# The eighth group of heads takes its own-segment products as narrow matmuls, with normalisation and sum two sub-steps later

## What was changed

Group 7 is handled as groups 0 to 6 are: four narrow products with the values stationary, the copy by ScalarE, the transposition by TensorE. Its copy and transposition stand in sub-step 2 of the next step, its normalisation in sub-step 3 (before: 1), the second sum of the pair in sub-step 4 (before: 2). The transposition of the sum, its copy and its difference move from sub-step 5 to 6; the output projection stays in 7.

```diff
--- before.py
+++ after.py
@@ -690,10 +690,7 @@
                     mm = nc.tensor.matmul(bank[:, at:at + 4 * VW], pr[:, 1, :],
                                           v_blk[:, i, k * HP + j, :, :].rearrange("p g w -> p (g w)"),
                                           start=True, stop=True)
-                    if n == 7:
-                        mm = nc.tensor.matmul(bank[:, at + 4 * VW:at + NG * VW], pr[:, 0, :],
-                                              v_own[:, u, i, k * HP + j, :], start=True, stop=True)
-                if t % 2 and n < 7:
+                if t % 2:
 
                     for h in range(4):
                         half, k = divmod(h, CH)
@@ -704,7 +701,7 @@
 
             def own_transposed(p, n):
 
-                pe.wait_ge(own_evac, 7 * p + n + 1)
+                pe.wait_ge(own_evac, 8 * p + n + 1)
                 nc.tensor.transpose(view(ps_o[n % 2][:, 4 * VW:4 * VW + 1], [(OW, 4), (1, HC)]),
                                     own_sb[:, n % 2, :], ident[:, :]).then_inc(own_back, 1)
 
@@ -725,10 +722,10 @@
                         project_v(p + 3)
                     if t == 4 and on(p):
                         maxima_transposed(p, 1)
-                    if t == 5 and on(p - 1):
-                        o_transposed(p - 1)
                     if t == 5 and on(p + 3):
                         project(p + 3, 1)
+                    if t == 6 and on(p - 1):
+                        o_transposed(p - 1)
                     if t == 7 and on(p - 1):
                         project_out(p - 1)
                     if t in (8, 9) and on(p - 2):
@@ -747,8 +744,8 @@
                         probs_times_v(p, u, t - 2)
                     if t < 2 and on(p - 1):
                         probs_times_v(p - 1, (u + 3) % RING, t + 14)
-                    if t == 0 and on(p - 1):
-                        own_transposed(p - 1, 6)
+                    if t in (0, 2) and on(p - 1):
+                        own_transposed(p - 1, 6 + t // 2)
                     if t >= 4 and t % 2 == 0 and on(p):
                         own_transposed(p, (t - 4) // 2)
                     if t == 3 and on(p + 3):
@@ -824,7 +821,7 @@
 
             def own_copy(p, n):
                 act.wait_ge(av_done, 16 * p + 2 * n + 2)
-                wait(act, own_back, 7 * p + n - 1)
+                wait(act, own_back, 8 * p + n - 1)
                 nc.scalar.activation(own_sb[:, n % 2, :], ps_o[n % 2][:, 512 - P:512],
                                      ACT.Copy).then_inc(own_evac, 1)
 
@@ -864,8 +861,8 @@
             def step(p, u):
                 for t in range(16):
 
-                    if t == 0 and on(p - 1):
-                        own_copy(p - 1, 6)
+                    if t in (0, 2) and on(p - 1):
+                        own_copy(p - 1, 6 + t // 2)
                     if t >= 4 and t % 2 == 0 and on(p):
                         own_copy(p, (t - 4) // 2)
                     if t == 4 and on(p):
@@ -1049,10 +1046,7 @@
 
             def normalise(p, n):
 
-                if n < 7:
-                    dve.wait_ge(own_back, 7 * p + n + 1)
-                else:
-                    dve.wait_ge(av_done, 16 * p + 2 * n + 2)
+                dve.wait_ge(own_back, 8 * p + n + 1)
                 i, jj = divmod(n, 4)
                 if jj == 0:
                     wait(dve, osum_done, 2 * p + i)
@@ -1178,11 +1172,11 @@
                         max_parts(p, 1)
                     if t in (0, 2) and on(p - 2):
                         s_low(p - 2, t // 2)
-                    if t == 1 and on(p - 1):
-                        normalise(p - 1, 6)
+                    if t in (1, 3) and on(p - 1):
+                        normalise(p - 1, 6 + t // 2)
                     if t == 3 and on(p + 4) and not (isinstance(p, int) and p == -4):
                         norm1_stats(p + 4, u)
-                    if t == 5 and on(p - 1):
+                    if t == 6 and on(p - 1):
                         dve.wait_ge(oT_evac, p)
                         low_part(flat(oT_lo[:, :, :]), ps_d[1][:, :], flat(oT_hi[:, :, :]), oT_split)
                     if t == 6 and on(p + 4) and not (isinstance(p, int) and p == -4):
@@ -1215,8 +1209,6 @@
                         normalise(p, (t - 5) // 2)
                     if on(p + 1):
                         maxima(p + 1, t)
-                    if t == 1 and on(p - 1):
-                        normalise(p - 1, 7)
 
             norm1_stats(0, 0)
             norm1(0, 0)
@@ -1314,7 +1306,7 @@
                         wait(pool, qkv_done, 3 * (p + 3))
                         nc.gpsimd.tensor_tensor(flat(h_lo), flat(h32), flat(h_hi).bitcast(F32),
                                                 ALU.subtract).then_inc(h_split, 1)
-                    if t == 2 and on(p - 1):
+                    if t == 4 and on(p - 1):
                         sum_groups(p - 1, 1)
                     if t == 3 and on(p - 1):
                         pool.wait_ge(res_loaded, 32 * p)
```

## The program it belongs to

```python
out = _attn(q, k, v)                       # own segment, 128 keys
dil_idx = jnp.arange(0, SEG, DIL)          # DIL = 4: 32 keys
kd, vd = k[:, :, :, dil_idx, :], v[:, :, :, dil_idx, :]
w = 1.0 / (2 * NN)                         # NN = 2
for off in range(1, NN + 1):
    for sign in (-1, 1):
        n = seg_ids + sign * off
        valid = (n >= 0) & (n < S)
        nc = jnp.clip(n, 0, S - 1)
        cross = _attn(q, kd[:, nc], vd[:, nc])
        out = out + jnp.where(valid[None, :, None, None, None], cross * w, 0.0)
return out @ Wo + bo
...
x = x + ga * attention(layernorm(x) * (1 + ca) + sa)
x = x + gb * experts(layernorm(x) * (1 + cb) + sb)
```

## The kernel as it stood

| | before |
|---|---|
| time, median of 3 (lowest to highest) | 2512.07 us (2509.1 to 2512.6) |
| the profiled execution: time, span | 2511.31 us, 2509.5 us |
| granted TensorE clock, mean | 0.979 |
| TensorE matmuls, weight loads: busy | 2440.9 us (97%), 2179.6 us (87%) |
| VectorE, ScalarE, GpSimd: busy | 84%, 66%, 49% |
| chain that ended last: TensorE, VectorE | 95%, 2% |

### One profiled run, no edit

The page is one execution under the profiler, slowest core; times in us unless marked ns, Lnnn a source line. Parts: engine busy times, 40 slices in busy tenths (PEclk is TensorE's granted clock), DMA queues, the critical chain, the costliest instruction groups (busy, mean ns, idle before and its releaser), DMA issues.

```text
span 2509.5 us, 69339 instructions
## 1 busy us (share of the span) xinstructions
PE 2440.9 (97%) x25064; PEld 2179.6 (87%) x25064; DVE 2109.3 (84%) x5471; ACT 1650.2 (66%) x3559; POOL 1226.6 (49%) x1233
## 2 busy tenths in 40 slices
PE   3899999999999999999999999999999999999997
PEld 3788898898898898898888889889889889889886
DVE  5668888888888888888888888888888888888884
ACT  4556666666666676676667666666666666666652
POOL 5344455455455455455455455445445545545432
PEclk8689999999999999999999999999999999999998
DMA  8535544544644654653653564564554464465410
GB/s 157 86 62 90 99 74 87 100 76 84 101 77 81 102 79 80 101 86 77 97 89 76 94 93 75 91 97 74 88 99 76 85 100 78 82 101 79 71 40 24
DMA packets 226866, 213.69 MB, mean 85 GB/s; under 512 B 47184, under 2 KB 217816, under 8 KB 226528
## 3 DMA queue, kind: packets, MB, share of 16 engines
q1 hardware_dynamic: 226528, 209.26, 49.4%
HBM read 80.90 MB, written 22.37 MB: 41 GB/s over the span
## 4 chain that ended last, share of the span: by engine, by line
PE 95%; DVE 2%; issue 1%; POOL 1%; SPq 1%; DMA 0%; ACT 0%; POOLq 0%; DVEq 0%; ACTq 0%
PE ps_o L690 18%; PE ps_d L474 14%; PE ps_d L475 12%; PE ps_d L476 12%; PE ps_o L701 6%; PE ps_s L670 5%; PE ps_m L651 5%; PE ps_m L653 5%; PE ps_s L672 5%; PE ps_d L614 3%; PE ps_d L554 3%; PE ps_o L708 2%; PE ps_o L694 2%; PE ps_d L606 2%; PE ps_d L585 1%; PE ps_d L520 1%
## 5 line engine op out<-in xcount | busy, mean ns | idle before, releaser
L1046 DVE TENSOR_REDUCE mx<-ps_m 128x16 f32<-128x512 f32 x1024 | 699.0, 684 | 50.2 <-PE ps_m L653 44.5
L822 ACT ACTIVATE probs<-ps_s 128x512 f32<-128x512 f32 x1024 | 592.7, 592 | 157.2 <-PE ps_s L672 154.1
L690 PE MATMUL ps_o<-v_blk,probs 128*128 128x68 f32 x4096 | 660.9, 279 | 1.7 <-DVE o_grp L1064 0.9
L690 PEld LDWEIGHTS ps_o<-v_blk,probs 128*128 128x128 f32 x4096 | 555.4, 194 | 2.4 <-issue 1.1
L651 PE MATMUL ps_m<-KS,QS 96*128 96x128 bf16 x2048 | 346.0, 222 | 24.4 <-ACT KD L804 18.7
L670 PE MATMUL ps_s<-QS,KS 106*128 106x128 bf16 x2048 | 349.3, 224 | 2.8 <-DVE KS L994 2.8
L1294 POOL TENSOR_TENSOR s_act<-s_act,wexp 128x512 f32<-128x512 f32 x128 | 133.5, 1043 | 442.3 <-DVE wexp L1129 281.9
L653 PE MATMUL ps_m<-KD,QS 96*128 96x128 bf16 x2048 | 341.6, 220 | 0.0
L672 PE MATMUL ps_s<-QS,KD 106*128 106x128 bf16 x2048 | 341.1, 220 | 0.0
L670 PEld LDWEIGHTS ps_s<-QS,KS 106*128 106x128 bf16 x2048 | 190.5, 100 | 95.7 <-issue 81.6
L1064 DVE TENSOR_TENSOR o_grp<-ps_o,rsum 128x320 f32<-128x320 f32 x512 | 251.7, 492 | 17.6
(11 more groups left out here) (139 smaller groups left out, 6545.2 us busy)
## 6 DMA issues: line engine op xcount, KB each, us to landing
KS<-parts SPq DMA_DIRECT2D x384, 128.0 KB, 4.7
QS<-parts SPq DMA_DIRECT2D x384, 128.0 KB, 6.2
gates<-g_scr SPq DMA_DIRECT2D x64, 384.0 KB, 3.7
v_dil<-v_scr SPq DMA_DIRECT2D x256, 68.0 KB
x_in<-in_L_attn_x_dram SPq DMA_DIRECT2D x64, 256.0 KB, 4.2
x_res<-in_L_attn_x_dram SPq DMA_DIRECT2D x64, 256.0 KB, 2.8
out_dram<-x_res SPq DMA_DIRECT2D x64, 256.0 KB, 4.6
QS<-mT SPq DMA_DIRECT2D x256, 20.0 KB
```

The source lines that it names most:

```text
L690: mm = nc.tensor.matmul(bank[:, at:at + 4 * VW], pr[:, 1, :], v_blk[:, i, k * HP + j, :, :].rearrange("p g w -> p (g w)"), start=True, sto ...
L822: nc.scalar.activation(probs[:, t % PROBS, :, :, :].rearrange("p k n q -> p (k n q)"), ps_s[t % 2][:, :], ACT.Exp).then_inc(exp_done, 1)
L1046: nc.vector.tensor_reduce(mx[:, i, j, :, :].rearrange("p k s -> p (k s)"), ps_m[t % 2][:, :].rearrange("p (s n) -> p s n", n=ND), AX_X, AL ...
```

## Timing with the edit

Change in run time: +1.3%.

The changed kernel takes 2545.1 us (median; 2542.7 to 2546.7), the kernel before 2512.3 us in the same comparison: a ratio of 1.0132, interval 1.012 to 1.0144. It is slower by 32.8 us, that is 0.51 us in each of the 64 pairs.

The account below looks back on a forecast made before the run. TensorE, busy 97% of the span, was taken as the bound. Per pair, 0.23 us saved against 0.4 us of standing still, times 64, gave 11 us slower: 2521 us, range 2496 to 2536.

Parts of the forecast that it names:

- the size of the standstill: TensorE before the output projection in sub-step 7: predicted to stand still some 0.4 us in each pair.
- the way through ScalarE and VectorE: Copy and difference between the summed output's transposition and the output projection: 0.60 + 0.69 us, estimated 1.5 us with hand-overs.
- work in between: TensorE's sub-step 6 work between the narrow products' end and the output projection: 1.11 us, where about 4 us lay before.
- the expert transpositions: TensorE transpositions following group 7's products: 0.58 us behind narrow ones against 0.48 behind wide ones, so 0.10 us more.
- The gain: Group 7's sub-steps on TensorE: 0.80 us removed, narrow passes, transposition and dearer expert transpositions added; net 0.23 us less a pair.
- The later sum: The pair's second sum on GpSimd, moved later: claimed to have room, done well ahead of sub-step 6.
- The strongest way to the other side: Hand-overs around the output projection cost next to nothing, wait 0.15 us or less: about 2503 us; chance of faster 0.24.

## Afterwards

### Why the prediction was right in direction and wrong in size

- **The main cause of the outcome.** TensorE stands still before each output projection, because the transposition of the summed output was moved one sub-step closer to it. With this move alone in the kernel before, the time was 2551.3 us (1.6% slower than before); with this move alone undone in the changed kernel it was 2507.2 us (0.2% faster than before). With the same matmuls and the same order, but the low part of the output left out so that the projection no longer waits for VectorE's difference, it was 2509.0 us. The prediction named this cause and said "slower"; its sum said 11 us (its forecast, 2521 us, lies 9 us above the kernel before) and measured were 33 us. The time, 2545.1 us, lies outside the range of 2496 to 2536.

- **The step that failed is the size of the standstill.** The prediction had the way through ScalarE and VectorE as 1.5 us against 1.11 us of work in between, 0.4 us left. Measured, the stretch around it (sub-steps 4 to 9) grew by 0.68 us a pair, which is 44 us in all and not 26. Two sizes were short. The way took 1.40 us from the transposition's end to the first weight load (0.61 on ScalarE, 0.70 on VectorE, 0.02 to 0.05 us for each hand-over), and then the first matmul took 0.39 us where one in a running stream adds 0.12: 1.67 us in all, 0.17 more than the 1.5. And the transposition, which now stands behind the narrow products, takes 0.60 us in place of 0.44, a price that the prediction had seen at the expert transpositions (0.58 against 0.48) and not carried over. 1.67 - 1.11 + 0.16 = 0.72 us, against 0.68 measured. With the projection not waiting for VectorE, 0.55 of the 0.68 us went and 0.13 stayed.

- **A part of the work in between was no cover.** Of the 1.11 us, 0.10 was the dearer start of the scores behind the narrow products (0.16 us where they take 0.06 behind a transposition). The transposition now stands between the two and takes that price over, so 1.01 us of work is left. The wait that the trace shows is 1.40 - 1.01 = 0.4 us (22.0 us in the 55 pairs between 300 and 2380 us). That this equals the prediction's 0.4 is luck: the prediction counted the new start of TensorE in it, and the 0.27 us of that start come on top.

- **The gain was right within 0.05 us.** The prediction had 0.23 us a pair from the removed wide products, net of the narrow ones, the transposition back and the dearer expert transpositions. Measured over sub-steps 0 to 3: -0.45, -0.05 and +0.34, of which 0.12 is the next point; without it -0.28 us. The 0.05 us that the prediction left out is the transposition back of group 6, which took 0.16 us behind the wide products and takes 0.11 now.

- **Left out: a second small wait.** TensorE comes to sub-step 2 half a microsecond sooner and finds group 6 not normalised: VectorE was done at 1224.88, and the weights of the next products were loaded from 1225.00. This stretched four passes from 0.45 to 0.56 us. With VectorE made to normalise that group earlier, these sub-steps were 0.12 us shorter, so it is a wait and no price of the products; but that kernel took 2572.3 us, since VectorE and GpSimd then held each other up elsewhere. In the list of waits it stands with 0.5 us in all: the ends of matmuls in the profile are modelled, and such a short wait leaves no gap between them.

- **The terms put together.** -0.28 + 0.12 + 0.68 = +0.52 us a pair, 33 us. The prediction had -0.23 + 0.4 = +0.17, 11 us.

- **The later sum was harmless**, as said: even with the transposition in sub-step 5, GpSimd's last addition ended 0.5 us before it (1205.15 and 1205.66).

- **The strongest way to the other side**, hand-overs that cost next to nothing, was half true: the hand-overs are 0.02 to 0.05 us each. But the two instructions alone take 1.3 us, more than the work in between, and the start afterwards costs 0.27 us.

- The Trainium skill, "TensorE: Matmul & The Clock Gate", "Step-by-step: what each phase is for", says that TensorE pulls weight loads ahead of matmuls in flight and reorders nothing else. The traces agree: in a running stream the projection's weights were being loaded 0.12 us behind those before them, while the matmuls before were in flight; behind the wait load and matmul began together (1235.92), and the 0.27 us showed. It fits two parts: 0.11 us to the next load (1236.03), and 0.28 us for a matmul from start to end, of which a stream shows 0.12. No run took the two apart.

### What to carry to other kernels

When a producer is moved later on a saturated engine, measure the round trip to its consumer (each instruction on the other engines, plus 0.02 to 0.05 us for a hand-over, plus the new start of the waiting engine, 0.27 us here) against the work that is left in between, counted at the new place; everything above it is paid in each round. Count as work only what doesn't change when the producer moves in front of it. A saving in the steady rhythm may be eaten by a slot that was moved only for company: here the sum was ready early enough for the old slot, and the same change with that slot kept is the better kernel. Moving one engine's instructions can bring them beside another engine's that lengthen them: here VectorE's normalisation made earlier saved 0.12 us a pair and cost 0.67 us elsewhere. Such a reordering is to be measured and not reckoned.

### What the runs showed of the hardware

- A switch from 32-column products back to 128-column weights costs 0.10 to 0.19 us each. Four transpositions took 0.58 to 0.60 us behind narrow products and 0.44 to 0.48 otherwise; the first scores took 0.16 us and 0.06, the first matmul of a projection 0.31 us (1227.03) and 0.12. The weight loads of the transpositions sit idle for 0.20 us there with nothing in the profile to wait for.

```profile
1227.03 0.31 PE ps_d L474
```

- VectorE and GpSimd hold each other up, and in the cases read here the one that started second took longer. With nothing changed but the place of an instruction, VectorE's cast of 80 columns went from 232 to 643 ns in the mean, because half of the casts came to start during a GpSimd addition and ended with it (1.14 us). Of two additions or subtractions side by side, GpSimd's took 1.67 us when VectorE's had started 0.05 us before it; when GpSimd's had started first it took 1.17 us, and VectorE's 1.23 us in place of 0.69. The Trainium skill, "SBUF — State Buffer", "Who interferes with whom", says that casts and tensor_scalar instructions can take a port pair that GpSimd uses too, under an exclusive lock for the whole instruction, and that a tensor_tensor with two inputs from SBUF contends with GpSimd's reads. The three groups of VectorE that grew are of these kinds; and the reduction of the maxima, which the page excepts, kept its 0.68 us (683 and 681 ns).
